# Value products that stay outstanding across the batches of an attention and expert kernel

### What is the reference?

```python
Q = heads(Wq, bq); K = heads(Wk, bk); V = heads(Wv, bv)
scores = jnp.einsum('bhid,bhjd->bhij', Q, K) / scale
QJ = jnp.einsum('bhid,hde->bhie', jnp.tanh(Q), J_attn)
delta = jnp.einsum('bhie,bhje->bhij', QJ, jnp.tanh(K))
scores = scores + lambda_attn * delta
scores = jnp.where(causal, -jnp.inf, scores)
probs = jax.nn.softmax(scores, axis=-1)
out = jnp.einsum('bhij,bhjd->bhid', probs, V)
...
h = _layernorm(x, axis=-1) * (1 + ca) + sa
x = x + ga * _L0_attn_ref(h, ...)
h = _layernorm(x, axis=-1) * (1 + cb) + sb
x = x + gb * _L0_ffn_ref(h, ...)      # each row through one of 8 experts
```

### What does the change do?

The list of outstanding products now lives across batches, and each entry names its batch. Scores of the first two units of the next batch are issued ahead of the last two units' products of the batch before; only after the last batch is the list emptied. ScalarE copies the last half of a batch after the exponentials of the next batch's second unit, as it did already from group to group, and at once only in the last batch.

```diff
@@ ScalarE @@
-                        if u == LAG - 1 and g:
-                            evacuate(b, g - 1, 1)
+                        if u == LAG - 1 and b * NG + g:
+                            before = b * NG + g - 1
+                            evacuate(before // NG, before % NG, 1)
                 if body == "last":
                     begin_tiles()
-                evacuate(b, NG - 1, 1)
+                    evacuate(b, NG - 1, 1)
@@ TensorE @@
+            trail = []
+
             def attention(b, body):
-                trail = []
                 for g in range(NG):
...
-                        trail.append((g, u))
+                        trail.append((b, g, u))
                         if len(trail) > LAG:
-                            products(b, *trail.pop(0))
-                for g, u in trail:
-                    products(b, g, u)
+                            products(*trail.pop(0))
             attention(0, "first")
             for b in range(1, B - 1):
                 attention(b, "middle")
             attention(B - 1, "last")
+            for unit in trail:
+                products(*unit)
```

### What does the profiler show before the change?

How to read it: one execution, slowest core, us unless ns; L and a number is a source line. 1 busy time by engine, 2 the same in 40 slices (tenths; PEclk the granted TensorE clock), 3 DMA queues, 4 the chain that set the end, 5 groups by cost and what they waited for, 6 DMA issues and landing times.

```text
span 763.0 us, 15337 instructions
## 1 busy us (share of the span) xinstructions
PE 676.8 (89%) x5199; PEld 341.9 (45%) x5199; DVE 542.5 (71%) x1248; ACT 500.7 (66%) x1182; POOL 257.0 (34%) x340
## 2 busy tenths in 40 slices
PE   3668899999999998999999989999998989898793
PEld 2244334333333433444334434343443325888793
DVE  6969766887866787777667878778877802797553
ACT  1422577766768876667877676867576788666572
POOL 2006609200201843513129334120261300456643
PEclk9956899999999999999999999999999999999997
DMA  8377542333321250614304324326131463532510
GB/s 223 138 241 258 201 138 70 127 108 105 119 64 64 71 180 10 202 34 162 119 18 132 120 86 128 115 102 168 38 103 44 169 206 107 164 100 77 157 35 11
DMA packets 56213, 89.88 MB, mean 118 GB/s; under 512 B 11025, under 2 KB 26925, under 8 KB 55880
## 3 DMA queue, kind: packets, MB, share of 16 engines
q1 hardware_dynamic: 50484, 79.01, 33.2%
q0 software_dynamic: 3392, 7.90, 2.9%
q10 hardware_dynamic: 2260, 2.00, 0.9%
HBM read 50.07 MB, written 36.86 MB: 114 GB/s over the span
## 4 chain that ended last, share of the span: by engine, by line
PE 53%; DVE 17%; ACT 11%; DMA 6%; issue 6%; SPq 3%; ACTq 1%; POOL 1%; DVEq 0%; POOLq 0%
PE PS L1259 15%; PE PS L1219 12%; PE PS L1285 11%; ACT arenaA L1041 7%; DVE PS L1704 5%; PE PS L1347 3%; DVE block_max L1711 3%; PE PS L1336 3%; ACT arenaB L958 2%; PE PS L1289 2%; SPq L395 2%; DVE arenaB L1382 2%; PE PS L1224 1%; DMA arenaB<-r_den 1%; DVE arenaA L1382 1%
## 5 line engine op out<-in xcount | busy, mean ns | idle before, releaser
L1041 ACT ACTIVATE arenaA<-PS 128x512 f32<-128x512 f32 (+3 forms) x768 | 332.3, 497 | 142.8 <-PE PS L1289 97.1
L1704 DVE CUSTOM_DVE_ANT_0 PS<-PS,mask 128x1024 f32<-128x1024 f32 (+3 forms) x256 | 261.4, 1035 | 87.9 <-PE PS L1219 84.8
L1285 PE MATMUL PS<-arenaA 99*128 99x512 bf16 (+3 forms) x768 | 221.3, 332 | 14.6 <-ACT arenaA L1041 11.6
L1219 PE MATMUL PS<-arenaA 96*128 96x512 bf16 (+3 forms) x768 | 200.1, 337 | 19.8 <-DVE block_max L1711 7.9
L1285 PEld LDWEIGHTS PS<-arenaA 99*128 99x128 bf16 x768 | 71.5, 97 | 202.1 <-ACT arenaA L1041 143.1
L1259 PE MATMUL PS<-arenaA,Vs 128*9 128x512 f32 (+3 forms) x1536 | 158.3, 488 | 0.0
L1711 DVE TENSOR_REDUCE block_max<-PS 128x8 f32<-128x1024 f32 (+1 forms) x96 | 100.3, 1045 | 29.6 <-PE PS L1224 27.8
L1219 PEld LDWEIGHTS PS<-arenaA 96*128 96x128 bf16 x768 | 66.9, 100 | 84.8 <-DVE maxima L1704 28.2
L1289 PE MATMUL PS<-after,identb 128*128 128x128 bf16 x512 | 104.3, 221 | 0.0
L857 POOL DMA_INDIRECT out_dram<-arenaA x46 | 46.8, 1018 | 79.6 <-DVE arenaA L1382 76.7
L1090 ACT ACTIVATE arenaA<-PS,b1p 128x128 f32<-128x128 f32 x184 | 53.0, 375 | 26.1 <-PE PS L1336 26.0
(11 more groups left out here) (220 smaller groups left out, 686.9 us busy)
## 6 DMA issues: line engine op xcount, KB each, us to landing
arenaA<-k_parts SPq DMA_DIRECT2D x96, 128.0 KB, 2.7
arenaA<-q_parts SPq DMA_DIRECT2D x93, 128.0 KB, 2.6
o_raw<-OT SPq DMA_DIRECT2D x32, 256.0 KB, 2.0
arenaA<-by_expert SPq DMA_DIRECT2D x31, 192.5 KB, 3.1
q_parts<-arenaB SPq DMA_DIRECT2D x18, 256.0 KB, 3.4
k_parts<-arenaB SPq DMA_DIRECT2D x18, 256.0 KB, 4.3
arenaA<-in_L_ffn_W_dram SPq DMA_DIRECT2D x2, 2048.0 KB, 10.7
w_turned<-arenaA SPq DMA_DIRECT2D x2, 2048.0 KB, 6.9
```

Of the source, the lines that this page charges most:

```text
L1041: a.activation(PT[:, u % EB, h, off:HALF], PS[:, 4 + n % SB_, off:HALF], ACT.Exp).then_inc(exp_ok, 1)
L1219: last = mm(PS[:, place + c0 // HALF, at:at + c1 - c0], SQ(g, h)[0:KROWS, t * P:(t + 1) * P], SK(g, h)[0:KROWS, c0:c1], start=(at == 0), s ...
L1285: last = mm(bank[:, off:HALF], SK(g, h)[0:MROWS, kb * P:(kb + 1) * P], SQ(g, h)[0:MROWS, qc * HALF + off:(qc + 1) * HALF], start=True, sto ...
L1704: v.tensor_tensor_reduce(out=src, in0=src, in1=mask[:, S - n:S], scale=1.0, scalar=-3e38, op0=ALU.add, op1=ALU.max, accum_out=maxima[:, pl ...
```

### What were the times without the change?

| what | value |
| --- | --- |
| time, median of 3 | 765.92 us (765.19 to 767.51) |
| span of the profiled execution | 763.0 us |
| TensorE busy | 676.8 us (89%) |
| VectorE busy | 542.5 us (71%) |
| ScalarE busy | 500.7 us (66%) |
| exponentials (L1041) | 332.3 us, 768 instructions |
| scores (L1285) | 221.3 us, 768 instructions |
| value products (L1259) | 158.3 us, 1536 instructions |
| copies of the output (L1022) | 32 instructions, 578 to 637 ns each |

### What was predicted before the run?

The prediction took TensorE to set the attention stage's pace, ScalarE close behind. Gains of 0.3 us at each of the first two boundaries and 0.65 us at the last made 1.25 us: 764.7 us, range 763.3 to 766.5.

### Faster or slower?

About level: a run takes 0.36% more time than it did.

The kernel with the change took 767.9 us (median, 765.04 to 771.78), against 765.5 us before (763.56 to 767.51). The ratio is 1.0036, with a 95% interval of 1.0018 to 1.0053. The change made the kernel slower by about 2.4 us, where a gain of 1.25 us was forecast.

The account below looks back on a forecast made before the run.

Parts of the forecast that it names:

- What limits the stage: Attention stage: TensorE sets the pace, 89% busy, ScalarE close behind; at a batch boundary only ScalarE starves, idle 2.66 us.
- The earlier scores, about 0.65 us: At each batch boundary, two units' products move behind the new scores, which then start about 0.65 us earlier.
- The net of 0.3 us at the first two boundaries: ScalarE's exponentials start about 0.8 us earlier, less 0.5 us for the copy between them: 0.3 us gained at each.
- The 0.65 us at the last boundary: At the boundary into the last batch, the whole 0.65 us of the earlier score start was taken as gain.
- The copy moved back by about 3.5 us: ScalarE's last output copy of a batch moves back about 3.5 us, and behind it store, denominators and thirteen loads.
- The room of 4 us on the sync queue: Sync queue, last load issued at 377.17, next store at 381.88: 4 us of room should just cover the copy's slip.
- The way to a slower time: Late stores and denominators stall in-order VectorE some 1 us per boundary, giving 768.5 us; chance of slower 0.06.

Follow-up runs that it names:

- the mended one: The full change with thirteen loads put behind the reciprocals' loads on the sync queue and VectorE's denominators step set later, against the kernel before: 763.56 us, ratio 0.9972.

### Why was the prediction wrong?

**Main cause.** The kernel with the change took 767.9 us against 765.5 us before, because the last batch of the four uses the copied output sooner than the others do, and the copy now comes too late for it. The change puts ScalarE's copy of a batch's last output half behind the exponentials of the next batch's second unit. In the first group of the last batch the attention's denominators (the softmax sums, by whose reciprocals VectorE divides the output) are wanted only 7.0 us after that copy (copy 510.95, reciprocal 517.92, in the kernel before). The copy came 3.9 us later (515.58, with 0.7 us of delay from earlier stretches taken off), which left 3.1 of the 7.0 us. Copy, store, load and the start of the reciprocal took 5.2 us (515.58 to 520.75), 2.1 us more than that. The load of the denominators was late by this, and VectorE, which runs in order, waited 2.07 us for it and 2.19 us, in place of 0.76, for the reciprocals. With the list of outstanding products emptied and the copy made at once at this one boundary, the kernel took 764.18 us, ratio 0.9983 to before; with the change at this boundary alone it took 767.81 us, ratio 1.0030, where the full change has 1.0036. The late copy alone, with the products as before, took 770.14 us, ratio 1.0068.

**What limits the stage.** The forecast said that TensorE sets the pace, with ScalarE close behind, and that at the boundary only ScalarE starves. The trace agrees. Over the boundary of batches 1 and 2 TensorE had one wait of 0.55 us for VectorE just ahead of the block of products and none between the block and the first score, while ScalarE stood idle 2.66 us, and 2.36 us with the change.

**The earlier scores, about 0.65 us.** Right, to its size. The first score of batch 2 came 0.65 us earlier (365.94, less 1.04 us of delay from the start, against 365.55) and the first exponential 0.80 us earlier, as forecast. At the first two boundaries the late copy alone cost 0.34 and 0.35 us and the full change gained 0.30 and 0.31 us, so there the earlier scores are worth 0.64 and 0.66 us.

**The net of 0.3 us at the first two boundaries.** Right: 0.30 and 0.31 us.

**The 0.65 us at the last boundary.** Wrong: 3.58 us lost in the profiled execution, in the stretch from the last first-half copy of batch 2 to the second-half copy of batch 3's first group. The scores did start 0.65 us earlier there too (16.51 in place of 17.16 us behind the copy), but the late steps took more than that away. A gain of that size did not appear with most of the lateness mended either. With thirteen loads of the sync queue and the denominators step set later, the stretch took 54.94 us with the change and 54.67 us without. As VectorE then still waited 0.62 us for the reciprocals, against 0.22 us, and two profiles of the same code differ by 0.25 us in this stretch, what the earlier scores alone are worth there stays open.

**The copy moved back by about 3.5 us.** Too small. It moved by 4.6 us at the boundaries of batches 0 and 1 and of batches 1 and 2 (after taking off the delay from the start), as the two units before the copy hold eight exponentials with normalising steps between them, and by 3.9 us at the last boundary.

**The room of 4 us on the sync queue, which should just cover the slip.** This is the step that failed. The forecast read one boundary, that of batches 1 and 2, where the last load was issued at 377.17 and the next store at 381.88, and took it for all three. There the denominators come 15.0 us after the copy (365.68 to 380.71) and the reciprocals only in the next group. The last batch does these steps in its first group, and its first group runs faster, without normalising steps: 7.0 us for the denominators, and 3.5 us of room from the last load (522.19) to the next store (525.64), less 0.6 us in which that load is issued. The copy slipped by 3.9 us, more than the 2.9 us left in that room. And the forecast set the slip against the room on the queue alone, not against the distance from the copy to its use: 7.0 less 3.9 us is 3.1 us, for a chain of 5.2 us. In the changed kernel the queue ran without a gap, and the store came at 528.03:

```profile
516.19 0.33 SPq L446 DMA_DIRECT2D o_raw<-OT  x1
518.46 0.58 SPq L500 DMA_DIRECT2D DENP<-o_raw  x1
...
527.39 0.59 SPq L436 DMA_DIRECT2D Vs<-arenaB  x1
528.03 0.59 SPq L446 DMA_DIRECT2D o_raw<-OT  x1
528.66 0.44 SPq L504 DMA_DIRECT2D r_den<-DENP  x1
```

The queue also stood still for 2.3 us from the store (516.19) to the load that reads what it wrote (518.46), as it waits there for the store to land. The Trainium skill, "DMA: Bandwidth & Descriptors", section "Anatomy of one DMA — SWDGE (gpsimd) path", puts most of about 2 us of fixed cost of a transfer down to the confirmation that the last byte has landed; the 2.3 us here, and 2.06 us in the kernel before (511.58 to 513.64), agree in size, though this is another path. No run here shortened this time. What helped was the copy made sooner, or the need set later.

Two parts of the loss could be taken away one after the other. With thirteen loads for the last batch's last group put behind the reciprocals on the sync queue, the wait for the reciprocals fell from 2.19 to 0.99 us and the kernel took 766.52 us, ratio 1.0011 (0.9996 to 1.0025). With VectorE's denominators step set later as well, no wait for the denominators was left and 0.62 us for the reciprocals, and the kernel took 763.56 us, ratio 0.9972 (0.9960 to 0.9984), while the same two moves without the change gave a ratio of 1.0000 (0.9988 to 1.0011).

**The way to a slower time.** The forecast named it, stalls of VectorE for late denominators, with 768.5 us, close to the 767.9 us measured. But it took 1 us at each boundary where it was 3.6 us at one and none at the others, so the total is close by luck, and it gave slower 6 chances in 100.

**A part that no step of the forecast held: the clock.** Of the 3.58 us, about 1.6 us came in while TensorE ran at half clock. It paused 1.98 us for the late division, the granted clock was 0.50 (1.2 GHz) from 538.0 to 541.4, and the eight projection matmuls took 2.05 in place of 1.13 us. The division itself began 2.0 us late. In the kernel with the change at the last boundary alone, the pause was 1.68 us, the clock stayed at 1.00, the division began 1.8 us late and the boundary lost 1.80 us. The Trainium skill, "TensorE: Matmul & The Clock Gate", section "What's actually happening", says that the clock of the array is set to one of two levels by how busy it was lately; the 0.50 and 1.00 in these rows agree. By the two sizes of the last boundary the change comes to +1.2 us (1.80 less 0.61) or +3.0 us (3.58 less 0.61), and the medians differ by 2.4 us, between the two. How many executions have the drop was not recorded, so that the scatter of the changed kernel (765.04 to 771.78) comes from it is argued and not shown. The clock also fell at other places, in the kernel before too (at 687 to 690 and 710 to 714 us), so the drop at the boundary need not be the whole of the scatter.

### What carries over to other kernels?

Before a copy, a store or any producer is moved back, look up each use of what it produces and its own distance, at every place where the code occurs: an unrolled first or last body may use it much sooner than the middle one. Room on a queue is not room at the consumer: list the chain copy, store, landing, load, landing, and compare its length (here 5.2 us from the copy at 515.58 to the reciprocal at 520.75) with the distance to the use, less the move (7.0 less 3.9, that is 3.1 us). The difference, 2.1 us, is the wait that VectorE showed (2.07 us). And put loads that nobody needs for a long time behind short ones that the next step waits for.

### What was not expected of the hardware?

A pause of TensorE of 1.98 us, behind eight microseconds in which it was busy throughout (528 to 536), was followed by a fall of the clock to 1.2 GHz for 3.4 us (538.0 to 541.4), at a cost of about 1.6 us, nearly as much as the pause. In the kernel with the late copy alone, whose projection waited 1.88 us, it fell from 540.3 to 543.7, again at 1.6 us. Pauses of 1.68 us and less before the projection (0.54 us in the kernel before, 0.41 us in the mended one) had no such drop in the profiled executions.

The length of the pause alone does not tell whether the clock falls. In the changed kernel it fell once more in the last group of the last batch, from 630.4 to 633.7. The waits of TensorE in the nine microseconds before were 0.43 us (to 621.34), 0.26 us (to 625.31) and 0.59 us (to 629.72). The stretch took 15.40 us, where all other kernels had 14.17 or 14.18 us there, so this fall cost 1.2 us:

```profile
629.00:630.00 1.00, 0.41 (x2) 0.10 (x1) 0.00 (x0) 1.00 (x4) 0.00 (x0) 1.00 0.98 344
630.00:631.00 1.00, 1.00 (x9) 0.12 (x8) 0.00 (x0) 1.00 (x3) 0.00 (x0) 0.56 1.05 392
631.00:632.00 1.00, 1.00 (x9) 0.13 (x2) 0.00 (x0) 0.13 (x1) 0.00 (x0) 0.50 0.46 168
```

In the kernel before, the same waits of 0.26 and 0.59 us end at 621.07 and 625.48, and the clock stayed at 1.00 from 610 to 645. So neither fall is tied by these profiles to one length of pause.
